# A two-layer cross-attention kernel: the context of its first layer comes transposed from memory and is normalised there with broadcast row statistics

**Profile.** The page is one execution under the profiler, slowest core; times in us unless marked ns, Lnnn a source line. Parts: engine busy times, 40 slices in busy tenths (PEclk is TensorE's granted clock), DMA queues, the critical chain, the costliest instruction groups (busy, mean ns, idle before and its releaser), DMA issues. The chain is left out here.

```text
span 1462.4 us, 32669 instructions
## 1 busy us (share of the span) xinstructions
PE 1408.9 (96%) x10688; PEld 1229.8 (84%) x10688; DVE 903.3 (62%) x2844; ACT 883.1 (60%) x2219; POOL 255.8 (17%) x291
## 2 busy tenths in 40 slices
PE   4899999999999997999999999999998899999998
PEld 4788888888888886788888888888887699999998
DVE  4677777777777774777777776677768444132311
ACT  3677777777767774776666666666666543232322
POOL 2222222222222222111122212111111101010100
PEclk9999999999999998999999999999999799999999
DMA  7876777777777777678777787678778260202010
GB/s 175 154 123 117 116 124 121 122 121 122 122 122 120 121 144 159 132 125 131 126 118 120 140 131 135 117 123 126 127 139 146 64 192 1 69 0 67 0 46 23
DMA packets 113086, 163.76 MB, mean 112 GB/s; under 512 B 14590, under 2 KB 84222, under 8 KB 113022
## 3 DMA queue, kind: packets, MB, share of 16 engines
q1 hardware_dynamic: 113022, 162.93, 62.4%
HBM read 62.23 MB, written 9.83 MB: 49 GB/s over the span
## 5 line engine op out<-in xcount | busy, mean ns | idle before, releaser
L465 ACT ACTIVATE p<-p,p_min 100x361 f32<-100x361 f32 x512 | 306.4, 598 | 211.3 <-DVE p_min L570 207.2
L570 DVE CUSTOM_DVE_ANT_0 p<-scores,mask_add 100x361 f32<-100x361 f32 x512 | 264.8, 517 | 9.2 <-PE scores L735 9.2
L520 ACT COPY pT<-turned 121x300 f32<-121x300 f32 x512 | 208.3, 407 | 86.2 <-PE turned L792 85.3
L792 PEld LDWEIGHTS turned<-ident,p 100*121 100x121 f32 x1536 | 224.0, 187 | 43.2 <-issue 14.0
L792 PE MATMUL turned<-ident,p 100*121 100x100 f32 x1536 | 253.3, 274 | 5.4 <-DVE p L630 4.6
L548 DVE RECIPROCAL p_rec<-p_sum 100x1 f32<-100x1 f32 x512 | 82.2, 161 | 279.6 <-PE scores L735 260.3
L630 DVE TENSOR_SCALAR p<-p,p_rec 100x361 f32<-100x361 f32 x512 | 237.4, 464 | 0.3
L735 PE MATMUL scores<-k_st,q_st 96*100 96x362 f32 x512 | 200.4, 391 | 13.1 <-issue 10.8
L676 PE MATMUL work<-turned_hi,wk_hi 128*128 128x362 f32 x512 | 170.1, 332 | 1.4 <-POOL turned_lo L406 1.4
L676 PE MATMUL work<-turned_lo,wk_hi 128*128 128x362 f32 x512 | 169.7, 331 | 0.0
L676 PE MATMUL work<-turned_hi,wk_lo 128*128 128x362 f32 x512 | 168.7, 330 | 0.0
(11 more groups left out here) (165 smaller groups left out, 2816.5 us busy)
## 6 DMA issues: line engine op xcount, KB each, us to landing
k_st<-kT_hi SPq DMA_DIRECT2D x256, 181.0 KB, 5.9
k_st<-kT_lo SPq DMA_DIRECT2D x128, 181.0 KB, 7.2
q_st<-qT_hi SPq DMA_DIRECT2D x64, 200.0 KB, 5.2
ctx_in<-in_ctx SPq DMA_DIRECT2D x16, 726.0 KB
ctx_in<-in_ctxT SPq DMA_DIRECT2D x16, 726.0 KB
q_st<-qT_lo SPq DMA_DIRECT2D x32, 200.0 KB, 5.2
hidden<-x_out SPq DMA_DIRECT2D x32, 200.0 KB
stage<-in_fc_w SPq DMA_DIRECT2D x8, 512.0 KB, 6.8
```

The costliest lines, as they stand in the source:

```text
L465: act.activation(p[:, h % 4, 0:S], p[:, h % 4, 0:S], ACT.Exp, bias=p_min[:, h % 4:h % 4 + 1], scale=-1.0, accum_out=p_sum[:, h % 4:h % 4 + ...
L520: act.copy(pT[:, g % 2, :, j, :], turned[0:KR, hh % 2, 0:KT * T].rearrange("p (k t) -> p k t", k=KT)).then_inc(pT_done, 1)
L570: dve.tensor_tensor_reduce(out=p[:, h % 4, 0:S], in0=scores[0:T, h % 2, 0:S], in1=mask_add[:, s.odd, :], scale=-SCALE, scalar=BIG, op0=ALU ...
L792: last = pe.transpose(turned[0:KR, hh % 2, k * T:(k + 1) * T], p[:, hh % 4, k * KR:(k + 1) * KR], ident[0:T, 0:T])
```

**Starting point.**

| what | value |
|---|---|
| time, median of 3 runs | 1469.94 us (1466.3 to 1471.74) |
| the profiled execution: time, span | 1464.22 us, 1462.4 us |
| busy: PE, DVE, ACT, POOL | 96%, 62%, 60%, 17% |
| DMA queue, share of 16 engines | 62.4% |
| bytes moved by it | 162.93 MB |

**Computes.**

```python
a = (audio_kv - mean) * rsqrt(var + 1e-5) * ln_gamma + ln_beta     # 361 rows of 512
Q, K, V = hidden @ Wq.T, a @ Wk.T, a @ Wv.T                        # 16 heads of 32
hidden = hidden + tanh(gate) * (softmax(mask(Q K^T * scale)) V) @ Wo.T
# second layer: layernorm of hidden instead, K and V from the raw context, biases
# then: hidden + gelu(layernorm(hidden) @ fc) @ proj
```

**Patch.** In the first layer (but for the first slot) PE no longer transposes the context, nor `x` (`xT` comes transposed from the host). The transposed context is loaded as in the second layer, and the rows are loaded too, for their statistics alone, three slots ahead. Reciprocal deviation and shift (121 x 2 x 3 numbers) are written to device memory and read back by a broadcast to 128 partitions; POOL multiplies and adds in place over 128 x 4 x 363. ACT's three scalings go, and ACT's split waits for POOL. The statistics move to steps 5 to 7, and `kT` has three buffers instead of four. Loads of the second layer's weights and constants move within slots 13 and 14.

```diff
 
 
-CTX_STATS_AT, CTX_AGGR_AT, CTX_SHIFT_AT = {10: 0, 11: 1, 12: 2}, 13, 14
-CTX_SCALE_AT = {15: (0, 2), 0: (1, 1), 1: (2, 1)}
+STATS_AT = {-2: {0: (11, 14, 15)}, -1: {1: (11, 14, 15)}, 0: {2: (1, 4, 10), 3: (11, 14, 15)}}
+STATS_LEAD, STATS_STEPS = 3, (5, 8, 10)
+FIRST_CTX_SCALE_AT = {(-2, 15): 0, (-1, 0): 1, (-1, 1): 2}
+KB = 3
 X_STATS_AT, X_AGGR_AT, X_SCALE_AT = 6, 7, 9
 
...
+def stats_in(s):
+
+    todo = [(Slot(at), steps) for at, steps in STATS_AT[s.at].items()] if s.at in STATS_AT else [(s.step(STATS_LEAD), STATS_STEPS)]
+    return [(q, steps) for q, steps in todo if q.real and q.layer == 0]
+
...
-        kT_hi, kT_lo = sb("kT_hi", [128, G, SE], F32R), sb("kT_lo", [128, G, SE], F32R)
+        kT_hi, kT_lo = sb("kT_hi", [128, KB, SE], F32R), sb("kT_lo", [128, KB, SE], F32R)
...
         def chunk_bank(n, c):
 
-            return side if n.at != 0 else (side, mixed, scores[:, 0, :], scores[:, 1, :])[c]
+            return (side, mixed, scores[:, 0, :], scores[:, 1, :])[c] if n.at == 0 else ctx_cols[:, c, :]
...
             def load_x(n, m):
 
-                at_least(sp, xT_made, n.n + 1)
-                if m.layer == 1:
+                if n.layer == 0:
+                    at_least(sp, xT_done, n.n + 1)
+                else:
+                    at_least(sp, xT_made, n.b + 1)
+                if m.layer == 0:
+                    sp.dma_start(x_cols[:, :, :], a["xT"][bass.ds(m.b, 1), :, :, :].rearrange("o p c t -> p (o c) t")).then_inc(x_loaded, 16)
+                else:
                     at_least(sp, x_stored, 16 * (m.b + 1))
-                sp.dma_start(x_in[:, :], row3(a["x"] if m.layer == 0 else hidden, m.b)).then_inc(x_loaded, 16)
-
-            def load_context(n, m):
-
-                if m.layer == 0:
-                    at_least(sp, cT_made, C * n.n + C)
-                    sp.dma_start(ctx_in[:, :, :], a["ctx"][bass.ds(m.b, 1), :, :, :].rearrange("o k p d -> p (o k) d")).then_inc(ctx_loaded, 16)
+                    sp.dma_start(x_in, row3(hidden, m.b)).then_inc(x_loaded, 16)
+
+            def load_rows(m):
+
+                if m.at == 1:
+                    sp.wait_ge(cT_made, C)
                 else:
-                    at_least(sp, cT_made if n.layer == 0 else cT_done, C * n.n + C)
-                    sp.dma_start(ctx_cols[:, :, :], a["ctxT"][bass.ds(m.b, 1), :, :, :].rearrange("o c p s -> p (o c) s")).then_inc(ctx_loaded, 16)
+                    at_least(sp, ctx_stats, KT * m.n)
+                sp.dma_start(ctx_in, a["ctx"][bass.ds(m.b, 1), :, :, :].rearrange("o k p d -> p (o k) d")).then_inc(rows_loaded, 16)
+
+            def load_cols(n, m):
+
+                if n.layer == 1:
+                    sp.wait_ge(cT_done, C * (n.n + 1))
+                elif n.at > 0:
+                    sp.wait_ge(c32_done, C * (n.n + 1))
+                sp.dma_start(ctx_cols[:, :, :], a["ctxT"][bass.ds(m.b, 1), :, :, :].rearrange("o c p s -> p (o c) s")).then_inc(ctx_loaded, 16)
+
+            def write_stats(m):
+
+                sp.wait_ge(ctx_shift, m.n + 1)
+                sp.dma_start(stat_rows[m.odd, :, :].rearrange("w (k p) -> p w k", p=KR), ctx_rs_nm[:, :, :], allow_slow_non_contiguous=True).then_inc(stat_written, 16)
+
+            def read_stats(m):
+
+                sp.wait_ge(stat_written, 16 * m.n)
+                sp.dma_start(ctx_stat[:, :, :].rearrange("p w s -> p (w s)"),
+                             stat_rows[m.odd:m.odd + 1, :, :].rearrange("o w s -> o (w s)").broadcast_to([128, 2 * SP])).then_inc(stat_back, 16)
...
                 if m.real:
                     load_x(n, m)
-                if n.real:
-                    at_least(sp, mask_ready, n.n)
                 if s.real:
                     stack_k(s, G - 1)
                 if n.real:
                     load_mask(n)
+                if s.at == 0:
+                    write_stats(m)
+                for q, _ in stats_in(s):
+                    if q.at > 2:
+                        load_rows(q)
                 if m.real:
-                    load_context(n, m)
+                    load_cols(n, m)
+                if m.real and m.layer == 0:
+                    read_stats(m)
+                if s.at == 13:
+                    constants1()
                 if s.at == 14:
...
 
+                    for q, _ in stats_in(s):
+                        if q.at > 3:
+                            write_stats(q)
                     stack_q(n)
                     for g in range(G - 1):
                         stack_k(n, g)
+                if s.at == 0:
+                    write_stats(Slot(3))
...
+            def row_stats(q):
+
+                pool.wait_ge(ctx_aggr, KT * (q.n + 1))
+                pool.tensor_tensor(ctx_ve[:, :], ctx_mv[:, :, 1], eps[0:KR, :].broadcast_to([KR, KT]), ALU.add).then_inc(ctx_var, 1)
+                pool.wait_ge(ctx_var, q.n + 1)
+                if q.at == 1:
+                    pool.wait_ge(ctx_scaled, KT)
+                elif q.at > 1:
+                    pool.wait_ge(stat_written, 16 * q.step(-1).n)
+                pool.tensor_tensor(ctx_rs, ctx_ve[:, :], minus_half[0:KR, :].broadcast_to([KR, KT]), ALU.pow).then_inc(ctx_rstd, 1)
+
+            def normalise(m):
+
+                pool.wait_ge(ctx_loaded, 16 * m.n)
+                pool.wait_ge(stat_back, 16 * m.n)
+                pool.tensor_tensor(ctx_cols[:, :, :], ctx_cols[:, :, :], ctx_stat[:, 0, :].unsqueeze(1).broadcast_to([128, C, SP]), ALU.mult).then_inc(ctx_times, 1)
+                pool.wait_ge(ctx_times, m.n)
+                pool.tensor_tensor(ctx_cols[:, :, :], ctx_cols[:, :, :], ctx_stat[:, 1, :].unsqueeze(1).broadcast_to([128, C, SP]), ALU.add).then_inc(ctx_normed, 1)
...
+                for q, _ in stats_in(s):
+                    row_stats(q)
+                if m.at >= 1 and m.layer == 0:
+                    normalise(m)
...
-            def context_affine(y, k):
-
-                act.wait_ge(ctx_shift, y.n + 1)
+            def context_affine(k):
+
+                act.wait_ge(ctx_shift, 1)
                 act.activation(ctx_in[:, k, :], ctx_in[:, k, :], ACT.Identity, bias=ctx_nm[:, k:k + 1], scale=ctx_rs[:, k:k + 1]).then_inc(ctx_scaled, 1)
...
-                        act.wait_ge(xT_made, n.n + 1)
+                        if n.layer == 0:
+                            act.wait_ge(x_loaded, 16 * (n.n + 1))
+                        else:
+                            act.wait_ge(xT_made, n.b + 1)
                         at_least(act, q_made, n.n)
-                        act.copy(xT_hi[:, :, :], side[:, 0:C * T].rearrange("p (c t) -> p c t", c=C)).then_inc(xT_hi_done, 1)
...
-                        if n.layer == 0:
-                            act.wait_ge(cT_made, C * n.n + c + 1)
+                        if n.at == 0:
+                            act.wait_ge(cT_made, c + 1)
+                        elif c == 0 and n.layer == 0:
+                            act.wait_ge(ctx_normed, n.n)
                         elif c == 0:
-                            act.wait_ge(ctx_loaded, 16 * (n.n + 1))
...
-                        if h in CTX_STATS_AT:
-                            k = CTX_STATS_AT[h]
-                            dve.wait_ge(ctx_loaded, 16 * (m.n + 1))
+                    for q, (stats_at, aggr_at, shift_at) in stats_in(s):
+                        if stats_at <= h < stats_at + KT:
+                            k = h - stats_at
+                            dve.wait_ge(rows_loaded, 16 * (q.n + 1))
                             dve.bn_stats(ctx_st[:, k, :], ctx_in[:, k, :]).then_inc(ctx_stats, 1)
-                        if h == CTX_AGGR_AT:
+                        if h == aggr_at:
                             for k in range(KT):
                                 dve.bn_aggr(ctx_mv[:, k, :], ctx_st[:, k, :]).then_inc(ctx_aggr, 1)
-                        if h == CTX_SHIFT_AT:
-                            dve.wait_ge(ctx_rstd, m.n + 1)
-                            dve.scalar_tensor_tensor(ctx_nm[:, :], ctx_mv[:, :, 0], -1.0, ctx_rs[:, :], ALU.mult, ALU.mult).then_inc(ctx_shift, 1)
+                        if h == shift_at:
+                            dve.wait_ge(ctx_rstd, q.n + 1)
+                            dve.scalar_tensor_tensor(ctx_nm, ctx_mv[:, :, 0], -1.0, ctx_rs, ALU.mult, ALU.mult).then_inc(ctx_shift, 1)
...
-                    if n.real and h == XT_AT:
-                        if n.layer == 0:
-                            pe.wait_ge(x_loaded, 16 * (n.n + 1))
-                        else:
-                            pe.wait_ge(x_ready, n.b + 1)
+                    if n.real and n.layer == 1 and h == XT_AT:
...
-                    for c in chunks_at(n, h) if n.layer == 0 else ():
+                    for c in chunks_at(n, h) if n.at == 0 else ():
                         if c == 0:
-                            pe.wait_ge(ctx_scaled, KT * (n.n + 1))
-                            pe.wait_ge(xT_done, n.n + 1)
-                        elif n.at != 0:
```

(97 more changed lines are left out.)

24 lines of the change are left out of this document (12 added, 12 removed).

**Forecast.** PE, busy throughout at full granted clock, was taken to bound the first layer. From 1470 us, 29 us of transposes went and 13 stalls of 2.8 us came: about 1478 us, with 1437 to 1510 us 8 times in 10.

**After the run.** The kernel now needs 7.7% more time.

The changed kernel takes 1580.13 us (median of 4 runs, 1579.82 to 1586.99) against 1469.48 us of the kernel before on the same chip: a ratio of 1.0766, with a 95% interval of 1.073 to 1.0801. It is slower by 110.7 us.

What follows compares the result with a forecast made beforehand.

Steps and rivals of the forecast that it cites:

- 2.8 us of stalls: First layer, 13 slots: PE stalls from late rows and late K stacks, expected at 2 to 3 us a slot.
- 1.9 us saved: PE, first layer: 12 context and 4 x transposes removed, about 1.9 us a slot, 29 us over 15 slots.
- the row load comes too late for the step that wants it: Row load behind the last K stacks: lands near step 7, DVE wants it at step 5 and stands still.
- slack of two steps: PE behind DVE's statistics: could run on for two steps; DVE's wait for the rows was to exceed this.
- the new traffic fills nearly all idle time: DMA, first layer: added transfers take nearly all of a slot's two idle stretches, about 4 and 2 to 3 us.
- the megabytes: DMA, each slot: 0.73 MB of columns and 0.37 MB of broadcast, 5.5 to 6.5 us at 170 to 200 GB/s.
- the small packets: DMA, each slot: 726 added packets of 4 bytes, estimated at 2 to 4 us.
- Late K stacks at step 0: Q stack and first K stack, landing about 5 us early before, queue behind the new transfers; PE needs them at step 0.
- GpSimd off the path: First layer: POOL's new work, with POOL 21 to 23% busy, was to lie off the path.

**Why the prediction was wrong.**

The forecast was 1478 us, slower by 0.6%, in a range of 1437 to 1510 us; the kernel took 1580.13 us, slower by 7.7%. The direction was right, the size was not. The work is cut into slots, one for each batch entry of a layer, of 16 steps each. For a slot of the first layer the sum had 2.8 us of stalls against 1.9 us saved, so 10 us more over slots 1 to 11. Measured were 83.5 us there, and 38.6 us at the start, for which the sum had nothing.

**The main cause, and the term that was mis-sized: the row load comes too late for the step that wants it.** The prediction had this: the load is issued behind the last K stacks (the transfers that rearrange K), lands near step 7 and is wanted at step 5. It put 2 to 3 us on this and on late K stacks together, for 13 slots, since PE was to have a slack of two steps, 4.4 us of a slot of 35.0. Measured: DVE stands for 7.1 us in each slot, and PE stops for 6.1 us of them. The slack was 1.0 us: PE runs on for 3.9 us, but DVE needs 2.9 us more, once the rows are there, for the `p` (the softmax weights) that PE waits for. Shown by taking the wait away alone: with every transfer in its place, but the statistics taken of other data, the kernel took 1485.58 us. The wait is therefore worth 94.6 of the 110.7 us, and a slot falls from 42.5 to 35.0 us. With the load merely issued ahead of two K stacks it took 1525.15 us.

**What the stop costs behind it was left out.** When PE stops for 6.1 us, its granted clock falls to 0.50, the 1.2 GHz level, and the first 3 to 6 us of work after it run at that level (matmuls start 0.43 us apart, then 0.24). Half of this makes an estimated 1.5 to 3 us more; with the stop 7.6 to 9.1 us. The slot without the wait is shorter by 7.5 us, and PE still stands for about 3% of it, 1.1 us. The Trainium skill, "TensorE: Matmul & The Clock Gate", section "HAM oscillation — how this bites in real kernels", describes the same: a PE that waits for a load again and again starts slow again and again. The trace agrees, once in each slot between 200 and 500 us, only that PE waits here for DVE, which waits for the load.

**The start was not in the sum at all.** The first result store comes 38.6 us later than before. Without the wait for rows it comes 23.3 us later, so 15.3 us are again rows that are loaded right before they are wanted. Without the way of the statistics through memory as well it comes 9.0 us later: 14.3 us are this round trip. In it SP lets a write of 726 numbers land, 8 us after its issue, before it issues the rest, and GpSimd waits for the broadcast, up to 14.3 us at once; what each of these waits costs was not taken apart. The cause of the last 9.0 us stays open.

**DMA was not full.** The prediction said that the new traffic fills nearly all idle time. But with all of it, and without the wait for rows, a slot takes 35.0 us at a DMA share of 0.82 to 0.84, where 0.72 to 0.76 was before: some 3 to 4 us more busy time. The prediction had 5.5 to 6.5 us for the megabytes and 2 to 4 us for the small packets; the latter was worked out from no row, and no run here prices it alone. In the changed kernel the engines even lie idle for some 8 us in the slot looked at. What counts is the order in the queue. The Trainium skill, "DMA: Bandwidth & Descriptors", section "Two DMAs through the same engine are not ordered", has descriptors within one queue of one DMA engine start in order. The runs fit this: the rows, issued at 287.06 us behind the K stacks, are there 10.9 us later, and with the load issued ahead of two K stacks DVE waits for no rows from 200 to 500 us.

**Late K stacks at step 0: not in this kernel.** PE never waits for a K stack between 200 and 500 us. Nor does it in the kernel of 1485.58 us, whose slots are as short as those before the change, with the columns, the broadcast and the small packets ahead of the first K stack, as the prediction feared. The stall appears with the rows ahead of two K stacks: 15.1 us in 300 us.

**The saving was mis-sized too, in the other direction.** 16 transposes of 0.121 us were to give 1.9 us a slot, 29 us in all. With the transposed loads, but without the row loads, the way of the statistics through memory and GpSimd's full passes, a slot of the first layer takes 34.2 instead of 34.9 us: 0.8 us; 19.5 us at the end of the first layer, of which 9.7 lie in the passage to the second. The mean of all matmuls is no price for the transposes in their place. In that run PE is busy for 98.4%, and its weight loads wait 5.5 us in 300 for GpSimd's low part (1.7 us before): some of the time that the transposes took is now a wait for the same context.

**GpSimd off the path: right.** With its two passes cut to 8 columns the kernel took 1579.75 us. With the rows early as well, cutting them gained nothing either (1534.67 us against 1525.15).

**What to carry to other kernels.**

A load is issued early enough only if it is early in its queue: count what stands ahead of it there, and compare the landing, not the issue, with the step that wants it. An engine that works in order and waits for such a load takes everything behind it along, here the softmax of all heads, although the statistics themselves were wanted only in the next slot. Before a value is sent through memory and back, look at the start of the pipeline, where no other work may hide it: here it cost 14.3 us.

**What the runs showed of the hardware.**

A DVE operation between two SBUF tiles can be held for the whole of a GpSimd operation. The timeline of the changed kernel:

```profile
310.22 3.03 POOL L469 TENSOR_TENSOR ctx_cols<-ctx_cols,ctx_stat 128x1452 f32<-128x1452 f32 x1 [1.12 <-DMA ctx_stat<-ctx_stat_rows]
...
310.57 2.89 DVE L710 TENSOR_SCALAR p<-p,p_rec 100x361 f32<-100x361 f32 x1
...
313.33 3.04 POOL L471 TENSOR_TENSOR ctx_cols<-ctx_cols,ctx_stat 128x1452 f32<-128x1452 f32 x1
...
313.45 0.51 DVE L650 CUSTOM_DVE_ANT_0 p<-scores,mask_add 100x361 f32<-100x361 f32 x1
...
313.89 2.68 DVE L710 TENSOR_SCALAR p<-p,p_rec 100x361 f32<-100x361 f32 x1
```

The scaling of `p`, 0.39 to 0.40 us when GpSimd is idle, takes 2.89 and 2.68 us and ends 0.2 us behind GpSimd's pass; the operation that reads `scores` in PSUM, during the second pass, keeps its 0.51 us. The Trainium skill, "SBUF — State Buffer", section "Who interferes with whom", says that of a `tensor_scalar` in a two-port mode and a GpSimd operation the one that comes first blocks the other for its whole instruction. The trace agrees on the block; it doesn't show the mode. The other surprise is the stop of 7.1 us at the turn of DVE's loop in the run with the turned loads only, whose cause is open.
